# Lane numbers and the triangle read from PSUM in three edge stages of a graph network

## The diff under test

The lane numbers are copied once per stage from SBUF to PSUM, and the one-hots read them there; in the second stage the triangle is copied too. The numbers of the copies are the same. In the first stage the space comes from moving `psS` into unused columns of `psE`. `hotW` (`tensor_scalar`) and `same` are left as they were, and so is the third edge stage.

```diff
-        def one_hots(dst, n):
+        def one_hots(dst, n, numbers=lane):
             return nc.vector.tensor_tensor(
-                dst, lane.unsqueeze(1).to_broadcast([P, dst.shape[1], P]),
+                dst, numbers.unsqueeze(1).to_broadcast([P, dst.shape[1], P]),
...
-            psS = ps("psS0", [R0, 512])
+            psS = psE[0:R0, 3 * P:4 * P]
+            numbers = ps("psK0", [P, 512])[:, 0:P]
...
+                    nc.vector.tensor_copy(numbers, lane)
...
-                        one_hots(hots[s][:, 0:half, :], 2 * n)
+                        one_hots(hots[s][:, 0:half, :], 2 * n, numbers)
...
-                        one_hots(hots[s][:, half:B0, :], 2 * n + 1).then_inc(s_hot, 1)
+                        one_hots(hots[s][:, half:B0, :], 2 * n + 1, numbers).then_inc(s_hot, 1)
...
+            psK = ps("psK1", [P, 4, P])
+            numbers, below = psK[:, 0, :], psK[:, 1, :]
...
+                    nc.vector.tensor_copy(numbers, lane)
+                    link(nc.vector.tensor_copy(below, K[:, CT:CP]))
...
-                        nc.vector.tensor_tensor(hotB[:, s, :, :], lane.unsqueeze(1).to_broadcast([P, U, P]),
+                        nc.vector.tensor_tensor(hotB[:, s, :, :], numbers.unsqueeze(1).to_broadcast([P, U, P]),
...
-                        nc.vector.tensor_tensor(hotA[:, s, :, :], lane[:, 0:TN].unsqueeze(1).to_broadcast([P, U, TN]),
+                        nc.vector.tensor_tensor(hotA[:, s, :, :], numbers[:, 0:TN].unsqueeze(1).to_broadcast([P, U, TN]),
...
-                        link(nc.vector.tensor_tensor(before[:, :, :], same[:, s, :, :], K[:, CT:CP].unsqueeze(1).to_broadcast([P, U, P]), ALU.mult))
+                        link(nc.vector.tensor_tensor(before[:, :, :], same[:, s, :, :], below.unsqueeze(1).to_broadcast([P, U, P]), ALU.mult))
...
+            numbers = ps("psK3", [P, 512])[:, 0:P]
...
+                    nc.vector.tensor_copy(numbers, lane)
...
-                    one_hots(hot[:, 0, :, :], 0).then_inc(s_hot, 1)
+                    one_hots(hot[:, 0, :, :], 0, numbers).then_inc(s_hot, 1)
...
-                            one_hots(hot[:, (r + 1) % 2, :, :], n + 1).then_inc(s_hot, 1)
+                            one_hots(hot[:, (r + 1) % 2, :, :], n + 1, numbers).then_inc(s_hot, 1)
```

## The computation

```python
h = relu(layernorm(x)); x = x + L0(h)   # attention: softmax per dst, then
    rst = segment_sum(h[src] * alpha[:, :, None], dst)
h = relu(layernorm(x)); x = x + L1(h)   # row = src, col = dst
    ew = where(row == col, 0, edge_weight)
    deg = segment_sum(ew, row)
    aggr_out = segment_sum(ew[:, None] * h[col], row)
h = relu(layernorm(x)); x = x + L2(h)   # messages by an MLP of the edge length, sums by dst
h = relu(layernorm(x)); x = x + L3(h)   # h[src] * dinv[src] * dinv[dst], sums by dst
```

## The kernel as it stood

| | value |
|---|---|
| time, median of 3 | 13363.95 us (13339.94 to 13407.72) |
| profiled execution, its own time | 13331.77 us |
| its span | 13330.0 us |
| PE busy | 6697.0 us (50%) |
| VectorE (DVE) busy | 6471.2 us (49%) |
| ScalarE (ACT) busy | 1622.1 us (12%) |
| GpSimd (POOL) busy | 7610.2 us (57%) |
| POOL busy, 300 to 4300 us (first edge stage) | 1783.30 us of 4000 |
| POOL busy, 4600 to 7000 us (second edge stage) | 2042.17 us of 2400 |
| POOL busy, 10100 to 13200 us (fourth edge stage and end) | 1781.60 us of 3100 |

### Profiler output for the unedited kernel

How to read it: one execution, slowest core, us unless ns; L and a number is a source line. 1 busy time by engine, 2 the same in 40 slices (tenths; PEclk the granted TensorE clock), 3 DMA queues, 4 the chain that set the end, 5 groups by cost and what they waited for, 6 DMA issues and landing times. The chain is left out here.

```text
span 13330.0 us, 159315 instructions
## 1 busy us (share of the span) xinstructions
PE 6697.0 (50%) x32248; PEld 5771.0 (43%) x32248; DVE 6471.2 (49%) x16756; ACT 1622.1 (12%) x2488; POOL 7610.2 (57%) x6452
## 2 busy tenths in 40 slices
PE   2444444444444555555555277777777633333332
PEld 1334434433434444444444166666666423333332
DVE  3434433443455565565655566666666522322224
ACT  0111111111111111111111011111111100000000
POOL 2444444444406888888888255555555256666663
PEclk7555555555555555555555588888788755555555
DMA  3222222222236666666666311111111011111111
GB/s 89 69 66 70 69 70 67 70 70 71 66 58 99 100 100 100 100 105 98 101 99 99 73 39 38 41 39 39 38 40 40 21 47 43 42 43 42 43 42 47
DMA packets 1200568, 864.24 MB, mean 65 GB/s; under 512 B 517544, under 2 KB 1034031, under 8 KB 1199862
## 3 DMA queue, kind: packets, MB, share of 16 engines
q0 software_dynamic: 386880, 430.42, 18.0%
q1 hardware_dynamic: 812380, 428.99, 13.4%
q10 hardware_dynamic: 1036, 1.96, 0.1%
HBM read 710.92 MB, written 149.65 MB: 65 GB/s over the span
## 5 line engine op out<-in xcount | busy, mean ns | idle before, releaser
L996 POOL DMA_INDIRECT sums<-sumrows,index x1612 | 2825.9, 1753 | 848.7 <-issue 400.6
L512 POOL DMA_INDIRECT rows<-table,index x1612 | 1648.6, 1023 | 2064.3 <-DMA index<-in_src_batches 1588.4
L1120 POOL DMA_INDIRECT rows<-table,index x1612 | 1572.7, 976 | 1548.8 <-DMA index<-in_src_groups 1021.0
L1370 POOL DMA_INDIRECT rows<-table,index x1612 | 1562.8, 969 | 1128.0 <-DMA index<-in_src_groups 639.0
L1406 PE MATMUL psS<-hot,rows 128*128 128x128 f32 x3224 | 963.4, 465 | 1556.3 <-DMA rows<-table,index 585.6
L1406 PEld LDWEIGHTS psS<-hot,rows 128*128 128x128 f32 x3224 | 769.6, 318 | 1750.1 <-issue 918.5
L973 PE MATMUL psX<-same,hotW 128*128 128x128 f32 x3224 | 831.4, 439 | 1294.4 <-DVE hotW L906 1031.1
L648 DVE TENSOR_TENSOR ACC<-ACC,psA 128x128 f32 x1612 | 464.6, 288 | 1997.5 <-remote 926.5
L973 PEld LDWEIGHTS psX<-same,hotW 128*128 128x128 f32 x3224 | 714.6, 326 | 1411.2 <-DVE hotW L906 1129.7
L1393 DVE TENSOR_TENSOR ACC<-ACC,psS 128x128 f32 x1612 | 465.5, 289 | 1393.7 <-issue 771.6
L1245 PEld LDWEIGHTS psS<-hot,mid 128*128 128x128 f32 x6448 | 1009.3, 230 | 204.3 <-issue 145.2
(11 more groups left out here) (258 smaller groups left out, 10210.5 us busy)
## 6 DMA issues: line engine op xcount, KB each, us to landing
relB<-rel_f SPq DMA_DIRECT2D x204, 512.0 KB
win<-table SPq DMA_DIRECT2D x1612, 64.5 KB
srow<-src_f SPq DMA_DIRECT2D x403, 256.0 KB
rows<-table,index POOLq DMA_INDIRECT x4836
er<-table SPq DMA_DIRECT2D x1632, 2.0 KB
sums<-sumrows,index POOLq DMA_INDIRECT x1612
ACC<-edge_marks SPq DMA_DIRECT2D x204, 96.0 KB
radius<-in_weight_rows SPq DMA_DIRECT2D x808, 8.0 KB
```

What stands on the lines that cost most here:

```text
L512: nc.gpsimd.indirect_dma_start(out=rows[:, r, k, :], out_offset=None, in_=table0[:, :], in_offset=bass.IndirectOffsetOnAxis(ap=index[:, r, ...
L996: nc.gpsimd.indirect_dma_start(out=sums1[u][:, :], in_=sums[:, s, u, :], in_offset=None, compute_op=ALU.add, out_offset=bass.IndirectOffse ...
L1120: nc.gpsimd.indirect_dma_start(out=rows[:, r, u, :], out_offset=None, in_=table2[:, :], in_offset=bass.IndirectOffsetOnAxis(ap=index[:, r, ...
L1370: nc.gpsimd.indirect_dma_start(out=rows[:, r, u, :], out_offset=None, in_=table3[:, :], in_offset=bass.IndirectOffsetOnAxis(ap=index[:, r, ...
```

## Measured

Run time went up by 1.3%.

The kernel after the change takes 13540.98 us (median of 10 runs, 13491.67 to 13566.04), the kernel before 13364.11 us on the same chip. The ratio is 1.0129, with a 95% interval of 1.0109 to 1.0149: slower by 1.3%, where 2.3% less time was forecast.

The account below looks back on a forecast made before the run. GpSimd, held up by two-SBUF comparisons, was taken to pace the second edge stage: -275 us there, 0 to -15 in the first, -25 in the fourth, copies under 2; sum about -310 us, 13055 us, range 12960 to 13210.

Parts of the forecast that it names:

- a comparison with both operands in SBUF holds up GpSimd: One-hot comparisons: a gather beside one with both operands in SBUF takes 2.31 us instead of 0.94; a PSUM operand avoids this.
- 2.24 us for an instruction with a PSUM operand: VectorE, 2048 elements: 2.24 us with a PSUM operand, 2.28 without, so its own instructions should not get shorter.
- paces the second edge stage: Second edge stage: GpSimd sets the pace, with 2825.9 us of issuing and only issue gaps between, apart from one wait.
- 275 us would be saved there: Second edge stage: scatters at 1.753 us against 1.54 undisturbed, 343 us of hold-up over 1612; 80% credited, -275 us.
- one way to end slower, at 13600 us: Faster scatters wait for transfers and PSUM accesses collide, ending at 13600 us; slower by over 0.5% given 0.03.
- scatters waiting for the round trip of earlier ones: Slower case: each scatter waits for the one four before it, so freed GpSimd time comes back as that wait.
- VectorE's reads of PSUM running into TensorE's writes: Slower case: with psS in psE's bank, 0.15 us on each of 1612 small adds, 240 us.
- the one on the first edge stage: First edge stage: gathers average 1023 against 940 ns, 134 us in all, but run ahead of need: 0 to -15 us.
- The fourth stage was forecast at -25 us: Fourth edge stage: mean 969 against 940 ns, 47 us in all, with 639 us of index waits: -25 us.

## Review

### Why the prediction was wrong

The prediction said that a comparison with both operands in SBUF holds up GpSimd, and one with an operand in PSUM doesn't. That was right: a gather beside a comparison took 2.31 us before and 0.95 after, and the comparison itself 2.28 us either way. The Trainium skill ("SBUF — State Buffer", section "SBUF: two separate sides") says the same: a VectorE instruction with two SBUF inputs and a GpSimd instruction that reads SBUF exclude each other by a lock. The trace agrees, as the gather's 2.31 and 0.95 us show. Where the prediction gave 2.24 us for an instruction with a PSUM operand, it halved a merged row; singly these took 2.28 us too, which changes nothing in its sum.

It said that GpSimd, by the time it spends on issuing scatters, paces the second edge stage, and that 275 us would be saved there. That was right too: the mean scatter went from 1753 to 1568 ns and the stage became 290 us shorter on the first chip and 265 us on the second. The prediction named one way to end slower, at 13600 us: scatters waiting for the round trip of earlier ones, and VectorE's reads of PSUM running into TensorE's writes. That this figure lies near the measured 13541 us is chance, since neither appeared: waits of GpSimd for its own scatters were 77.8 us before and 79.6 after, and the first stage's adds from PSUM took 288 ns in both.

The step that failed is the one on the first edge stage: "GpSimd idles 1588.4 us there waiting for indices, so gathers run ahead of need: 0 to -15 us". The idle time was real, and the gathers do run ahead. The conclusion that a faster pace of theirs could only help or do nothing was wrong: the engines beside an unbroken run of 32 gathers lose more time than beside one with breaks. The stage became 431 us longer, and that is the main cause of the slower kernel. The two comparisons in each batch had been holding back the third and fifth gathers; without that break VectorE, in the batch read, stood still for 35.19 us in one piece and had made 4 of the batch's 32 adds at the run's end instead of 13, so that the serial chain of the softmax was left for afterwards, and a batch took 79 us instead of 69.6.

The runs show it from both sides. On a second chip, with the first stage's comparisons alone moved to PSUM the kernel took 1.0271 of the time before; with these put back to SBUF and the rest of the change kept it took 0.9811; the first stage alone took 4161.3 us in the one and 3821.8 us in the other. With the whole change and short pauses of GpSimd before the fourth and sixth gathers it took 0.9795, and with the same pauses ahead of the first gather, which leave the run unbroken, 13677.11 us in one run against 13505.22 before. The change also moved psS, where TensorE puts the scores for the softmax, into the PSUM bank of psE; the prediction had named this as a risk. It isn't the cause: the sharing was still in place in the two fast kernels, and the kernel at 1.0271 did without it.

The fourth stage was forecast at -25 us, and no gain shows: 2690.8 us before and 2724.1 after on the first chip, while on the second chip it took 2699.7 us with PSUM and 2698.4 with SBUF. Its gathers did get shorter (969 to 946 ns), but their waits for indices took that back (639.0 to 701.5 us).

What stays open is by which path the gathers hold the other engines. It isn't the register loads alone: without them VectorE still waited 36.31 us, at a semaphore. Nor is it the 32 small loads that SyncE issues beside the gathers: without them it waited 34.16 us. Whether it is the gathers' transfers or GpSimd's work in issuing them isn't shown either. Why a gap of less than 2 us early in the run helps so much was not tried further.

### What to carry to other kernels

An engine that is idle half of the time can still set the pace, by what its faster work does to its neighbours: before hold-ups are taken from a run of indirect transfers, look at what the other engines did during such a run in the trace. If idle time that no finished work of another engine explains ("issue" or "remote" as its releaser) falls together with that run, its length and its breaks belong in the sum. And a change made in several stages is best costed and tried stage by stage: here the second stage's part is worth 265 to 290 us, and the first stage's costs 340 to 431 us.

### What the runs showed of the hardware

Beside an unbroken run of gathers, one issued every 1.25 us for 40 us, VectorE's instructions kept their durations (288 ns for an add), but its instruction stream stood still for up to 36.8 us, at register loads and at semaphores alike. TensorE slowed too: in the batch read, its matmuls of 0.37 us came one by one at 2475.12, 2476.52, 2479.33 and 2481.43 us. And SyncE (SP): its 32 small loads took longer to issue, by its timeline before

```profile
2501.53 47.39 SPq L484 DMA_DIRECT2D er<-table  x32
```

and after

```profile
2462.85 54.19 SPq L485 DMA_DIRECT2D er<-table  x32
```

The Trainium skill ("SBUF — State Buffer", section "Who interferes with whom") has it that DMA never contends with a compute engine. The adds' 288 ns agree with it. Whether the 35.19 us that VectorE loses go against it is open, since no run tells the gathers' transfers from GpSimd's work in issuing them.

With a break of under 2 us before the fourth and before the sixth gather the kernel took 13231.15 us, with the same pause ahead of the run 13677.11 us in one run: 3% of the kernel's time hung on where three microseconds of pause lay in a batch.
